# Slot mixture: steps in pairs, with odd steps' slots and mixes in other banks

### Which function is being tuned?

```python
def _L2_ffn_ref(x, phi, W, b):                       # x is the layer norm of the stream
    logits = jnp.einsum('bmd,dnp->bmnp', x, phi)     # n = 64 experts, p = 32 slots
    dispatch = jax.nn.softmax(logits, axis=0)
    bsz, m, n, p = logits.shape
    combine = jax.nn.softmax(logits.reshape(bsz, m, n * p), axis=-1).reshape(bsz, m, n, p)
    slots = jnp.einsum('bmd,bmnp->bnpd', x, dispatch)
    y = jnp.einsum('bnpd,nde->bnpe', slots, W) + b[None, :, None, :]
    out = jnp.einsum('bnpd,bmnp->bmd', y, combine)
    return out
x = x + _L2_ffn_ref(_layernorm(x, axis=-1), L2_ffn_phi, L2_ffn_W, L2_ffn_b)
x = x + _L3_xattn_ref(_layernorm(x, axis=-1), ctx_1024, ctx_1024, ...)
```

### What was edited?

Steps go in pairs: two fillings, the two mixes of the pair before, then four experts' products. Even steps keep their banks; odd steps' slots go to the banks of the turned shares, and odd steps' mixes to the half of the bank in which the maxima are swapped. VectorE's and ScalarE's work beside the steps is laid out anew: the sums of the next block (`add_up`), the exponentials, and in the last block the updates of x (`put`) and the layer norm. The banks of two of the next layer's queries are exchanged.

```diff
@@ -1855,11 +1855,13 @@
         flat4 = lambda bank: bank[:].rearrange("p a b s -> p (a b s)")
         norm = Norm(nc, core, st, "ln6", [flat4(turn_ps[0]), flat4(turn_ps[1]), flat(slot_ps[0]), flat(slot_ps[1])])
         kept = core.l1_asked[:].rearrange("p g h j k q -> p (g h j k q)")
-        core.l3_queries = queries = Queries(nc, core, st, core.l3, norm, [flat(swap_ps), flat4(expert_ps[0]), flat4(expert_ps[1]), flat(mix_ps)],
+        core.l3_queries = queries = Queries(nc, core, st, core.l3, norm, [flat(mix_ps), flat4(expert_ps[0]), flat4(expert_ps[1]), flat(swap_ps)],
                                             kept[:, 0:N], kept[:, N:2 * N], core.l3_values[:], [core.l3_ring[:, 1024 * n:1024 * n + 1024] for n in range(4)])
         block = st.block()
         quarter = lambda k: slice(4 * k, 4 * k + 4)
         wide = lambda v: v[:].unsqueeze(1).broadcast_to([128, 4, SC])
+        mixed = [mix_ps[:], swap_ps[:, 0, :].rearrange("p (t d) -> p t d", d=D)]
+        filled = [[bank[:] for bank in slot_ps], [bank[:].rearrange("p c t s -> p c (t s)") for bank in turn_ps]]
 
         @block.sync
         def _(sp):
@@ -1892,18 +1894,23 @@
                 pe.wait_ge(tall_done, j + 1)
                 if j:
                     pe.wait_ge(peak_done, j)
+                if j >= 2:
+                    pe.wait_ge(added, 8 * j - 8)
                 nc.tensor.matmul(swap_ps[:, 0, :], core.halves[:], tall[:], start=True, stop=True).then_inc(tall_swapped, 1)
 
             def swap_part(j):
                 pe.wait_ge(part_done, j + 1)
                 if j:
                     pe.wait_ge(total_done, j)
+                    pe.wait_ge(added, 8 * j - 2)
                 nc.tensor.matmul(swap_ps[:, 1, :], core.halves[:], part[:], start=True, stop=True).then_inc(part_swapped, 1)
 
             def turn(i, k):
                 pe.wait_ge(comb_done, 4 * i + k // 2 + 1)
                 if 8 * i + k >= 2:
                     pe.wait_ge(turn_taken, 8 * i + k - 1)
+                if i and k < 2:
+                    pe.wait_ge(slot_taken, 8 * i)
                 for c in range(2):
                     for tt in range(2):
                         last = nc.tensor.transpose(turn_ps[k % 2][:, c, tt, :], comb[:, 2 * k + tt, 128 * c:128 * c + 128],
@@ -1913,8 +1920,10 @@
             def fill_slots(i, g):
                 u = 8 * i + g
                 pe.wait_ge(share_done, 4 * i + g // 2 + 1)
-                if g:
-                    pe.wait_ge(slot_taken, u)
+                if g >= 2:
+                    pe.wait_ge(slot_taken, u - 1)
+                elif g:
+                    pe.wait_ge(turn_taken, 8 * i + 8)
                 else:
                     pe.wait_ge(logit_taken, min(8 * i + 16, 8 * I))
                     if 1 <= i < I - 1:
@@ -1923,7 +1932,7 @@
                     t = 2 * g + tt
                     for h in range(2):
                         rows = slice(64 * h, 64 * h + 64)
-                        last = nc.tensor.matmul(slot_ps[h][:, tt, :], core.xn[rows, t, :], spread[i % 2][rows, t, :],
+                        last = nc.tensor.matmul(filled[g % 2][h][:, tt, :], core.xn[rows, t, :], spread[i % 2][rows, t, :],
                                                 start=True, stop=True)
                 last.then_inc(slot_done, 1)
 
@@ -1946,12 +1955,16 @@
                 u = 8 * i + g
                 pe.wait_ge(expert_taken, 2 * u + 2)
                 pe.wait_ge(turn_taken, 8 * i + g + 1)
-                if u:
-                    pe.wait_ge(added, u)
+                if u >= 2:
+                    pe.wait_ge(added, u - 1)
+                if g == 1:
+                    pe.wait_ge(peak_done, min(i + 2, I))
+                if g == 7 and i + 1 < I:
+                    pe.wait_ge(total_done, i + 2)
                 for tt in range(2):
                     for c in range(2):
                         for j in range(4):
-                            last = nc.tensor.matmul(mix_ps[32 * j:32 * j + 32, tt, :],
+                            last = nc.tensor.matmul(mixed[g % 2][32 * j:32 * j + 32, tt, :],
                                                     combT[:, c, 2 * g + tt, 32 * j:32 * j + 32], outs[u % 3][:, c, j // 2, tt, :],
                                                     start=(c == 0), stop=(c == 1), tile_position=(0, 32 * j))
                 last.then_inc(mix_done, 1)
@@ -1973,8 +1986,6 @@
             for i in range(I):
                 ahead = i + 1 < I
                 if i:
-                    experts(i - 1, 7, 0)
-                    experts(i - 1, 7, 1)
                     mix(i - 1, 6)
                     swap_part(i)
                 if i and ahead:
@@ -1986,27 +1997,30 @@
                         if ahead and k + 2 < 8:
                             logits(i + 1, k + 2)
                         turn(i, k)
-                fill_slots(i, 0)
-                turn(i, 7)
-                for g in range(1, 8):
-                    if g == (1 if i else 2) and ahead:
+                for g in range(0, 8, 2):
+                    fill_slots(i, g)
+                    if g == 0:
+                        turn(i, 7)
+                    if g == (0 if i else 2) and ahead:
                         swap_tall(i + 1)
-                    fill_slots(i, g)
-                    experts(i, g - 1, 0)
-                    experts(i, g - 1, 1)
-                    if g >= 2:
+                    fill_slots(i, g + 1)
+                    if g:
                         mix(i, g - 2)
-            experts(I - 1, 7, 0)
-            experts(I - 1, 7, 1)
+                        mix(i, g - 1)
+                    for u in (g, g + 1):
+                        experts(i, u, 0)
+                        experts(i, u, 1)
             mix(I - 1, 6)
             norm.turn(pe, 0)
             mix(I - 1, 7)
             norm.turn(pe, 1)
+            pe.wait_ge(added, 8 * I - 1)
             queries.ask(pe, 0)
             norm.turn(pe, 2)
             pe.wait_ge(expert_taken, 16 * I)
             queries.ask(pe, 1)
             norm.turn(pe, 3)
+            pe.wait_ge(added, 8 * I)
             queries.ask(pe, 2)
             pe.wait_ge(added, 8 * I)
             queries.ask(pe, 3)
@@ -2029,7 +2043,7 @@
                 if u >= 3:
                     act.wait_ge(expert_done, 2 * u - 4)
                 for h in range(2):
-                    last = nc.scalar.activation(slots[u % 3][:, h], slot_ps[h][:], ACT.Copy)
+                    last = nc.scalar.activation(slots[u % 3][:, h], filled[g % 2][h], ACT.Copy)
                 last.then_inc(slot_taken, 1)
 
             def exp_comb(j, k):
@@ -2076,19 +2090,22 @@
                     if i and ahead and k + 2 < 8:
                         take_logits(i + 1, k + 2)
                     take_turned(i, k)
-                for g in range(8):
+                for g in range(0, 8, 2):
                     take_slots(i, g)
                     if g == 0:
                         take_turned(i, 7)
+                    take_slots(i, g + 1)
                     if ahead:
-                        h = g if i else g - 1
-                        if 0 <= h < 4:
-                            exp_comb(i + 1, h)
-                        if h == 0:
-                            exp_gap(i + 1)
-                        if 2 <= h < 6:
-                            exp_spread(i + 1, h - 2)
-                    elif g == 5:
+                        if g < 4:
+                            exp_comb(i + 1, g)
+                            if g == 0:
+                                exp_gap(i + 1)
+                            exp_comb(i + 1, g + 1)
+                        first = g - 2 if i else g - 4
+                        if first in (0, 2):
+                            exp_spread(i + 1, first)
+                            exp_spread(i + 1, first + 1)
+                    elif g == 4:
                         norm.begin()
                         norm.deviate(act, 0)
                     elif g == 6:
@@ -2228,7 +2245,7 @@
                 u = 8 * i + g
                 dve.wait_ge(mix_done, u + 1)
                 if i == 0:
-                    nc.vector.tensor_copy(acc[:, 2 * g:2 * g + 2, :], mix_ps[:, 0:2, :]).then_inc(added, 1)
+                    nc.vector.tensor_copy(acc[:, 2 * g:2 * g + 2, :], mixed[g % 2][:, 0:2, :]).then_inc(added, 1)
                 else:
                     if g == 0:
                         dve.wait_ge(scale_done, i)
@@ -2236,7 +2253,7 @@
                     for tt in range(2):
                         t = 2 * g + tt
                         last = nc.vector.scalar_tensor_tensor(acc[:, t, :], acc[:, t, :], scale[:, i, t:t + 1],
-                                                              mix_ps[:, tt, :], ALU.mult, ALU.add)
+                                                              mixed[g % 2][:, tt, :], ALU.mult, ALU.add)
                     last.then_inc(added, 1)
 
             def invert_tokens():
@@ -2287,8 +2304,6 @@
             for i in range(I):
```

(57 more changed lines are left out.)

### What did one profiled run look like?

The page is one execution under the profiler, slowest core; times in us unless marked ns, Lnnn a source line. Parts: engine busy times, 40 slices in busy tenths (PEclk is TensorE's granted clock), DMA queues, the critical chain, the costliest instruction groups (busy, mean ns, idle before and its releaser), DMA issues. The chain is left out here.

```text
span 973.3 us, 28543 instructions
## 1 busy us (share of the span) xinstructions
PE 837.2 (86%) x11467; PEld 628.7 (65%) x11467; DVE 720.2 (74%) x1700; ACT 576.7 (59%) x1328; POOL 425.5 (44%) x284
## 2 busy tenths in 40 slices
PE   5677997999289996899868999999999998978988
PEld 3455555887157766355646787878787877744567
DVE  5896767988745445898785858677686859889974
ACT  5563445777245553577686474765748483347874
POOL 4012303873067763696005333342616253619810
PEclk9798999999689997999988999999999999999999
DMA  7420001200611123000100100010000100000001
GB/s 223 133 88 1 1 1 63 119 2 1 238 47 53 53 50 101 1 2 2 55 1 3 29 4 29 4 29 4 29 29 4 31 3 3 3 2 1 2 2 44
DMA packets 27998, 36.16 MB, mean 37 GB/s; under 512 B 7163, under 2 KB 21820, under 8 KB 27102
## 3 DMA queue, kind: packets, MB, share of 16 engines
q1 hardware_dynamic: 22174, 27.92, 8.8%
q0 software_dynamic: 2496, 5.12, 1.9%
q10 hardware_dynamic: 3200, 1.31, 0.5%
HBM read 27.06 MB, written 7.27 MB: 35 GB/s over the span
## 5 line engine op out<-in xcount | busy, mean ns | idle before, releaser
L2222 DVE TENSOR_TENSOR soft_outs<-soft_expert_ps,soft_bias 128x512 f32<-128x512 f32 x128 | 87.2, 688 | 77.1 <-PE soft_expert_ps L1940 75.3
L1940 PE MATMUL soft_expert_ps<-soft_W,soft_slots 128*32 128x128 f32 x4096 | 126.3, 276 | 2.3 <-DVE soft_outs L2222 2.3
L1940 PEld LDWEIGHTS soft_expert_ps<-soft_W,soft_slots 128*32 128x32 f32 x4096 | 109.8, 111 | 21.4 <-issue 21.2
L2032 ACT ACTIVATE soft_slots<-soft_slot_ps 128x512 f32<-128x512 f32 x128 | 69.3, 596 | 65.0 <-PE soft_slot_ps L1926 65.0
L1043 POOL TENSOR_TENSOR l_prob<-l_prob,l_inv 128x1024 f32<-128x1024 f32 x48 | 91.4, 1905 | 32.4 <-DVE l_inv L1197 31.6
L2117 POOL TENSOR_TENSOR l_ring<-l_ring,soft_inv 128x1024 f32<-128x1024 f32 x15 | 35.1, 2369 | 105.3 <-DVE soft_inv L2215 54.6
L1887 PE MATMUL soft_slot_ps<-phi,xnT 128*128 128x256 f32 x256 | 69.2, 408 | 9.7 <-ACT soft_spread L2020 6.6
L1954 PE MATMUL soft_mix_ps<-soft_outs,soft_combT 128*32 128x128 f32 x2048 | 67.9, 273 | 2.2 <-DVE soft_acc L2238 2.2
L2117 POOL TENSOR_TENSOR soft_spread<-soft_spread,soft_inv 128x1024 f32<-128x1024 f32 x16 | 37.3, 2363 | 70.7 <-DVE soft_inv L2215 70.7
L1182 DVE TENSOR_REDUCE l_under<-l_score 128x16 f32<-128x1024 f32 x48 | 58.0, 1209 | 12.9 <-PE l_score L1266 7.5
L1887 PEld LDWEIGHTS soft_slot_ps<-phi,xnT 128*128 128x128 f32 x256 | 48.1, 201 | 21.0 <-ACT soft_spread L2020 7.4
(11 more groups left out here) (471 smaller groups left out, 2122.8 us busy)
## 6 DMA issues: line engine op xcount, KB each, us to landing
moe_w<-in_moe_W SPq DMA_DIRECT2D x2, 2048.0 KB, 9.8
soft_W<-in_soft_W SPq DMA_DIRECT2D x16, 256.0 KB, 2.8
kept<-early SPq DMA_DIRECT2D x1, 2048.0 KB, 6.2
l_keys<-in_moe_b SPq DMA_DIRECT2D x1, 2048.0 KB, 8.6
l_asked<-kept SPq DMA_DIRECT2D x1, 2048.0 KB, 13.0
x_tok<-in_x SPq DMA_DIRECT2D x4, 256.0 KB, 4.1
ctxT<-in_ctxT SPq DMA_DIRECT2D x1, 1024.0 KB, 7.4
moe_rows<-xn_tok SPq DMA_DIRECT2D x4, 256.0 KB, 3.5
```

The source lines that it names most:

```text
L1940: last = nc.tensor.matmul(expert_ps[c][32 * j:32 * j + 32, h, tt, :], slots[u % 3][:, h, tt, 128 * c + 32 * j:128 * c + 32 * j + 32], W[i ...
L2032: last = nc.scalar.activation(slots[u % 3][:, h], slot_ps[h][:], ACT.Copy)
L2222: nc.vector.tensor_tensor(outs[u % 3][:, c].rearrange("p h t d -> p (h t) d"), expert_ps[c][:].rearrange("p h t d -> p (h t) d"), bias[i % ...
```

### What were the times without the change?

| | us |
|---|---|
| time before, median of 3 (971.87 to 974.91) | 974.88 |
| the profiled execution's own time | 975.1 |
| span of the trace | 973.3 |
| PE / DVE / ACT / POOL busy in the span | 837.2 / 720.2 / 576.7 / 425.5 |
| fillings of the first and the last block begin | 507.7, about 820 |
| one middle block, from filling to filling | 604.26 to 648.95 |
| PE busy of the stretch 602.00 to 648.00 | 44.38 |
| in the last block, VectorE: update of x for two tiles; statistics of four; their aggregates; normalising of two with its small operations | 0.61; 0.86; 0.38; about 1.0 |

### What did the forecast say?

The prediction took TensorE to set the pace in the middle of a block. Six middle blocks -5.4, first block +1.6 and last block +2.0 summed to -1.8 us, giving 973.1 us, between 968.0 and 978.0 us.

### Did it help?

The kernel now needs 0.97% more time.

| | before | after |
|---|---|---|
| time, median of 8 | 973.28 us (971.87 to 975.27) | 983.11 us (981.54 to 984.41) |
| ratio, 95% interval | | 1.0097 (1.0083 to 1.0112) |
| time and span of the traced execution | 975.1, 973.3 | 979.29, 977.5 |

The change makes the kernel about 9.8 us slower. The two traced executions differ by 4.2 us only: the one of before lies 1.8 us over its median, the one of after 3.8 us under its own, and the stretch ahead of the mixture took 3.0 us less in the second. So the traces serve to place the loss, and timed runs to size it.

What follows compares the result with a forecast made beforehand.

Steps and rivals of the forecast that it cites:

- Changes of kind: Middle of a block, TensorE: pairing leaves three switches between fillings, products and mixes where six were, about 0.4 us off 7.64 us.
- four products in a row: In each pair, four experts' products have only two banks, so the third waits for VectorE's eviction: 0.15 to 0.2 us lost.
- The second set of banks: At the head of a block, most of a filling's wait for ScalarE's copy of the slots goes: 0.4 us a block.
- the middle blocks: Six blocks between first and last, each gaining 0.9 us from pairing and fewer waits for slots' copies: 5.4 us in all.
- The first block: At its end three of four sums stand together; TensorE's swap waits some 2.5 us longer: about +1.6 us with pairing's gain.
- The last block: Update of x, statistics and normalising fall behind the last experts, about 2.9 us of VectorE; slots 6 wait: about +2 us net.
- The rival named: Switches cost only 0.05 us each: middle gains 2.4 us, end blocks' 5 us wins, about 977.5 us; no own chance given.

### Why was the prediction wrong?

The main cause of the loss of 8.1 to 9.8 us is the place of three of the first block's four partial sums, which VectorE adds up for the next block's softmax. The change puts them behind the block's last eviction, where TensorE has no work until they are added up; it waits 4.75 us in place of 1.2, and its clock falls to half. With these additions moved up and all else of the change kept, the kernel took 973.15 us, against 973.17 before in the same rounds.

The prediction was 973.1 us, between 968 and 978, most likely a small gain. Its steps:

- *Changes of kind (between fillings, products and mixes) cost about 0.4 us a pair, and pairing halves them; four products in a row give back 0.15 to 0.2 us.* The mechanism was right and both terms were a little off. With half of each eviction left out a pair took 7.30 us, 0.34 us less than 7.64, so the changes of kind gave 0.34 us where 0.4 was put down; with whole evictions it took 7.55 us, so the two banks cost 0.25 us. A pair gained 0.09 us, not 0.2.
- *The second set of banks saves most of 5.1 us of waits for the slots' copies, 0.4 us a block.* Those waits went, but 5.6 us of waits for the copy of the last turned shares took their place, because those banks now hold the second filling; the new banks in the old order gave 0.07 us a block. With both terms the middle blocks gained 0.23 us each (44.70 to 44.47 us), not 0.9, so six give 1.4 us at most where 5.4 were put down. This miss of 4 us alone would have left the sum at 977.1 us, inside the range.
- *The first block loses 1.6 us net, as the swap waits some 2.5 us longer.* This is the step that failed most. The place was right and the wait grew by 3.5 us (1.2 to 4.75). What was left out is what the wait does to the engine that waits. In 4 us that run into the wait (539 to 543 us) TensorE was busy 0.71 us, and its granted clock fell from 1.00 to 0.50, from 2.4 to 1.2 GHz; the logits behind the wait then took 3.62 us in place of 1.89, and the second block 46.94 us in place of 44.29 without the wait. So in the traces the late sums cost 6.0 us in the first two blocks where 2.5 was put down: 3.37 in the first (44.27 to 40.90) and 2.65 in the second. With 64 small products that nothing needs put into the wait, the drop was gone and the time 3.7 us shorter (979.90 to 976.19), though the sums came no earlier. The Trainium skill has this pattern in "TensorE: Matmul & The Clock Gate", section "HAM oscillation — how this bites in real kernels": an engine that starves between bursts is throttled in the gap and starts the next burst cold. There it is a wait for DMA; this trace agrees, with VectorE as the one waited for.
- *The last block loses 2 us net.* Its stretch lost 5.0 us in the trace (51.78 to 56.76). The parts foreseen are there, the norm's work behind the last experts and the 0.53 us wait for late slots. Two were not: a filling that used to run during the tokens' sums now waits behind the second experts, and those experts ran at half clock (3.52 us against 1.96). With the sums early that drop is absent and the stretch is 55.16 us; with the last block also in single steps it is 52.28 us and the time 971.40 against 973.15 us.
- *The rival named, that changes of kind cost only 0.05 us each, so that all gains but 2.4 us vanish and the new waits win, 977.5 us.* It was the right side, but not by its reason: the changes of kind gave 0.34 us a pair, and the middle's gain went to the two banks of the products and to the new waits for turned shares. Its 5 us of new waits in the end blocks were the right place, short by the clock.

How the loss divides: the early sums take back 8.1 to 9.8 us of timed difference, by the two comparisons with before. Of this 3.7 us is the clock, by the small products in the wait, of which the traces show 2.9 us in the first two blocks; the rest is the wait itself and whatever follows it. The traces account for 7.2 us from the stage's first maxima to the next layer; the remaining part of the timed 9.8 us lies in runs that were not traced and stays open. The traced execution of before had a stretch at half clock in its first block, which cost it about 2.3 us (43.85 against 41.56 us with the new banks in the old order and no such stretch); if most executions of before do without it, that would fill most of the gap, but no run shows it. The profit of pairs stays open too: with early sums and the last block in single steps the ratio is 0.9978 (0.9964 to 0.9993), with the new banks and no pairs 0.9987 (0.9969 to 1.0006), and the two can't be told apart.

### What carries over to other kernels?

When work is regrouped, look first at the blocks that the loop treats apart, the first and the last: a gain of 0.2 us in each of five blocks was outweighed many times by one misplaced group of additions. Price a new wait of TensorE by its length and, as a risk, by the work behind it at half clock; if the wait can't be removed, small products in it that nothing needs are worth trying. A freed bank is not free: ask who must let go of the bank that takes its place.

### What did the runs show of the hardware?

One and the same wait does not always cost the clock. In the kernel before, TensorE waits 3.3 us for the maxima in the first block, and in its trace the next products ran at half clock:

```profile
516.00:522.00 6.00, 5.57 (x58) 3.92 (x62) 3.21 (x5) 4.59 (x16) 4.66 (x2) 0.50 0.01 3
```

With the new banks in the old order the same wait of 3.3 us is there, the clock stayed at 1.00, and the first block was 41.56 us long in place of 43.85:

```profile
505.00:545.00 40.00, 34.17 (x837) 28.36 (x839) 30.01 (x46) 22.41 (x58) 16.47 (x7) 1.00 0.02 3
```

The last block's wait of 2.6 us came with half clock in both traces of the change, and in the one with the small products in the first block's wait; with the sums early the wait is as long and the clock stayed at 1.00. So its length alone does not tell whether a wait of 2.6 to 3.3 us costs the clock, and what else decides was not tested. A second trace is worth its cost before a loss is put down to such a drop; the drop behind the 4.75 us wait was in both traces of the change.

VectorE's small operations on the tokens' sums, 128x16, take 0.17 us, but 2.28 us while GpSimd multiplies a 128x1024 tile. Three of them and a copy of 2.12 us stretch the wait in the last block, before the change as after. While GpSimd only fills a tile (MEMSET), they take 0.17 us. VectorE in the kernel after, then GpSimd:

```profile
824.64 2.28 DVE L2265 TENSOR_TENSOR soft_token<-soft_token,soft_scale 128x16 f32<-128x16 f32 x1
826.95 0.17 DVE L2267 TENSOR_TENSOR soft_token<-soft_token,soft_sums 128x16 f32<-128x16 f32 x1
```

```profile
817.59 9.30 POOL L2134 TENSOR_TENSOR soft_spread<-soft_spread,soft_inv 128x1024 f32<-128x1024 f32 x4 [17.13 <-DVE soft_inv L2232]
826.82 3.52 POOL L159 MEMSET l_values<- 128x4096 f32 x1
```

The Trainium skill, "SBUF — State Buffer", section "Who interferes with whom", describes a port pair that VectorE and GpSimd lock against each other, each for a whole instruction; these rows agree with it, as GpSimd's multiplications of this stage take 2.36 us each.
